# A fused transformer layer on eight cores: order of the first loads, and where three pairs of feed-forward chunks are quantised

## The edit

The scales and four chunks (0 and 1, then 2 and 3) are loaded in front of the keys; chunks 4 and 5 are issued behind the context, no longer behind piece 3. The context comes in halves of the keys (rows 0 to 127, 128 to 255) for two sequences at a time, and its product waits for each half. The ratios of the scales and pairs 0 and 1 are worked out in the head, around the softmax; pair 2 in steps 0 to 4; pair 3 in steps 6 to 11. Pieces 4 and 5 are loaded after units 1 and 2 have begun, and pieces 2 to 6 are shifted inside the steps, 2 in step 2 and 3 in step 4.

```diff
-        POINT_STEP = {2: 4, 5: 5, 8: 6, 10: 7, 12: 8, 14: 9, 16: 10, 18: 11, 21: 12, 23: 13, 25: 14}
-        LOAD_UNIT = {2: 6, 4: 7, **{2 * i - 10: i for i in range(SLOTS, 17)}, 23: 17}
+        POINT_STEP = {2: 2, 4: 3, 6: 4, 8: 5, 9: 6, 10: 7, 12: 8, 14: 9, 16: 10, 18: 11, 21: 12, 23: 13, 25: 14}
+        LOAD_UNIT = {1: 4, 2: 5, 4: 6, 5: 7, **{2 * i - 10: i for i in range(SLOTS, 17)}, 23: 17}
...
-        FF_SIZE_STEP = {2: 4, 3: 5, 6: 6, 8: 7, 15: 8, 19: 9}
-        FF_SCALE_STEP, FF_FLOOR_STEP, FF_ROUND_STEP = {4: 2, 11: 3, 23: 4}, {5: 2, 13: 3}, {0: 1, 7: 2, 16: 3}
-        FF_CAP_STEP, FF_LAST_STEP = {1: 1, 8: 2, 17: 3}, {1: 1, 9: 2, 17: 3}
+        FF_SIZE_STEP = {0: 5, 4: 6, 5: 7, 15: 8, 17: 9}
+        FF_SCALE_STEP, FF_FLOOR_STEP, FF_ROUND_STEP = {0: 2, 6: 3, 23: 4}, {1: 2, 7: 3}, {2: 2, 9: 3}
+        FF_CAP_STEP, FF_LAST_STEP = {3: 2, 10: 3}, {4: 2, 11: 3}
@@ sync
-            def load_ctx(b):
-                sp.dma_start(CN[:, b], ctx[b, 0:KH * P, :].rearrange("(h p) d -> p h d", p=P)).then_inc(ctx_in[b], 16)
+            def load_ctx(T, h, half):
+                b = QB * T + 2 * half
+                sp.dma_start(CN[:, b:b + 2, h], ctx[b:b + 2, h * P:(h + 1) * P, :].rearrange("b p d -> p b d")).then_inc(ctx_in[T][h], 16)
...
+            sp.dma_start(SQ[:], s_qkv).then_inc(scales_in, 16)
+            sp.dma_start(SO[:], s_o).then_inc(scales_in, 16)
+            load_ff(0)
+            load_ff(1)
             sp.dma_start(WqT, wq_t.rearrange("(k p) d -> p k d", p=P)).then_inc(wq_in, 16)
-            load_ff(0)
...
             sp.dma_start(Wk, wk.rearrange("(k p) d -> p k d", p=P)).then_inc(wk_in, 16)
-            load_ff(1)
-            for b in range(B):
-                load_keys(b)
-            sp.dma_start(SQ[:], s_qkv).then_inc(scales_in, 16)
-            sp.dma_start(SO[:], s_o).then_inc(scales_in, 16)
-            sp.dma_start(CL[0:B], ctx[:, KH * P, :]).then_inc(last_in, 16)
-            for b in range(QB):
-                load_ctx(b)
             load_ff(2)
             load_ff(3)
+            for b in range(QB):
+                load_keys(b)
             for b in range(QB, B):
-                load_ctx(b)
+                load_keys(b)
+            sp.dma_start(CL[0:B], ctx[:, KH * P, :]).then_inc(last_in, 16)
+            for T in range(NT):
+                for h in range(KH):
+                    load_ctx(T, h, 0)
+                    load_ctx(T, h, 1)
+            load_ff(4)
+            load_ff(5)
             sp.wait_ge(piece_in[3], 16)
-            for c in range(FF_SLOTS, NFF):
+            for c in range(6, NFF):
                 load_ff(c)
@@ tensor
-            def attend(T):
+            def attend_last(T):
                 pe.wait_ge(pt_ready, T + 1)
                 pe.wait_ge(qb_ready, 1)
                 pe.wait_ge(last_in, 16)
-                for j in range(QB):
-                    pe.wait_ge(ctx_in[QB * T + j], 16)
                 pe.matmul(ps[:, AV_BANK[T]], PTX[0:B, T, KH * P:KH * P + P], CL[0:B], start=True, ...)
+            def attend(T):
                 for h in range(KH):
+                    pe.wait_ge(ctx_in[T][h], 32)
                     for j in range(QB):
...
             turn_p(0)
+            attend_last(0)
+            turn_p(1)
             attend(0)
-            turn_p(1)
+            attend_last(1)
             attend(1)
@@ vector
+            ratios()
             ff_scales(0)
...
             ff_last(0)
-            ratios()
+            ff_scales(1)
+            ff_floor(1)
...
             finish_x(1)
-            ff_scales(1)
+            ff_rounded(1)
             residual_x(0)
             ln_apply(2, 0, x1n_ready)
+            ff_capped(1)
+            ff_last(1)
             residual_x(1)
...
             zero_point(1)
-            ff_floor(1)
-            zero_point(2)
-            zero_point(3)
@@ scalar
             for m in range(KC):
+                if m == 2:
+                    ff_sizes(2)
                 act.wait_ge(qt_done, m // 2 * 2 + 2)
...
+            ff_sizes(3)
...
             exp_x(1)
-            ff_sizes(2)
-            ff_sizes(3)
             p_turned(1)
             x1_high(0)
+            ff_sizes(4)
             x1_high(1)
@@ gpsimd
-            po.wait_ge(ctx_in[5], 16)
+            po.wait_ge(ctx_in[1][0], 32)
             load_piece(0)
             load_piece(1)
+            root(2)
+            root(3)
             load_piece(2)
             load_piece(3)
-            root(2)
-            root(3)
-            load_piece(4)
-            load_piece(5)
```

More of the change, by code:

```diff
@@ L228, in build @@
          i_step, i_scaled, last_scaled, i_clip, i_ready, last_ready, i_tr, z_ready, d_done, y_ready) = [sem(n) for n in names.split()]
-        ctx_in = [sem(f"ctx_in{b}") for b in range(B)]
+        ctx_in = [[sem(f"ctx_in{T}_{h}") for h in range(KH)] for T in range(NT)]
         keys_in = [sem(f"keys_in{T}") for T in range(NT)]
```

## The program it belongs to

```python
x = x + xattn(layernorm(x), ctx)        # one head, 257 keys a sequence; scores, softmax, attn @ ctx
x = x + attn(layernorm(x))              # 32 query heads, 8 kv heads, 4-bit weights with group scales, rope, causal
x = x + ffn(layernorm(x))

def _mx_quant(x, mbits):                # weights: mbits=1, activations: mbits=3; blocks of 32
    xb = x.reshape(s[:-1] + (s[-1] // 32, 32))
    amax = max(abs(xb), axis=-1)
    scale = exp2(floor(log2(amax)) - 2)
    return (_quant_elem(xb / scale, mbits) * scale).reshape(s)

def ffn(x):                             # 512 -> 1376 -> 512
    gate, up = _mx_linear(x, w_gate), _mx_linear(x, w_up)
    return _mx_linear(silu(gate) * up, w_down)
```

## Baseline

| what | value |
|---|---|
| time, median of 3 (lowest to highest) | 257.98 us (256.73 to 259.21) |
| profiled execution: its time, its span | 257.5 us, 255.7 us |
| spans of the eight cores | 247.4 to 255.7 us |
| busy: VectorE, TensorE, ScalarE | 195.9, 174.9, 154.4 us |
| ScalarE's size pass waits for chunks (four loads) | 16.5 us |
| bytes by the DMA engines | 35.60 MB, 139 GB/s on average |

### Profiler output for the unedited kernel

One profiled execution on the slowest core, in us unless ns is written; L12 is line 12 of the kernel. 1 busy time (PEld: TensorE's weight loads), 2 busy tenths in 40 slices (PEclk: granted clock), 3 DMA queues, 4 the chain that ended last, 5 costly groups with the idle time before them and its releaser, 6 DMA issues.

```text
span 255.7 us, 4204 instructions; the slowest of 8 cores (247.4 to 255.7 us)
## 1 busy us (share of the span) xinstructions
PE 174.9 (68%) x1606; PEld 112.7 (44%) x1606; DVE 195.9 (77%) x323; ACT 154.4 (60%) x367; POOL 25.8 (10%) x41
## 2 busy tenths in 40 slices
PE   0497943873802767887897589697677969809954
PEld 0386821122502434654565357465445646604422
DVE  0406986558572899979999992799997999685993
ACT  2124203302607999889989983974599969851431
POOL 0200000222000000000000000000000000020770
PEclk9999996577785899799999967779999979956999
DMA  6899999689999368444487405950999000500002
GB/s 155 250 327 331 319 329 304 215 122 147 178 209 324 93 103 255 80 79 82 85 201 192 84 0 87 147 97 4 153 206 204 7 0 16 101 0 0 0 0 85
DMA packets 27587, 35.60 MB, mean 139 GB/s; under 512 B 18472, under 2 KB 18856, under 8 KB 27568
## 3 DMA queue, kind: packets, MB, share of 16 engines
q1 hardware_dynamic: 24688, 24.85, 34.4%
q0 software_dynamic: 2880, 10.49, 25.1%
HBM read 40.97 MB, written 0.52 MB: 162 GB/s over the span
## 4 chain that ended last, share of the span: by engine, by line
DVE 33%; DMA 17%; PE 15%; ACT 13%; SPq 12%; issue 7%; POOL 2%; POOLq 1%; DVEq 0%
DMA region<-ctx 7%; DMA WR<-pieces 6%; DVE region L809 6%; PE ps L552 6%; ACT ps L1034 5%; DMA FA<-ff 4%; SPq L358 4%; DVE FI L691 4%; DVE region L851 3%; SPq L360 3%; ACT ps L1096 3%; PE ps L505 3%; DVE FM L682 2%; PE ps L585 2%; ACT region L1049 2%
## 5 line engine op out<-in xcount | busy, mean ns | idle before, releaser
L479 PE MATMUL ps<-lnT,WR 128*128 128x256 f16 x384 | 58.6, 297 | 33.3 <-ACT ps L1034 27.8
L1034 ACT ACTIVATE ps<-ps,RQ 128x256 f32<-128x256 f32 x144 | 59.0, 629 | 3.4 <-PE ps L479 3.3
L479 PEld LDWEIGHTS ps<-lnT,WR 128*128 128x128 f16 x384 | 35.1, 104 | 55.3 <-ACT ps L1034 47.5
L552 PE MATMUL ps<-region,WR 128*128 128x256 f16 x256 | 34.8, 285 | 9.5 <-DVE ps L884 6.9
L1096 ACT ACTIVATE ps<-ps,RO 128x256 f32<-128x256 f32 x90 | 34.9, 535 | 7.9 <-PE ps L552 7.6
L552 PEld LDWEIGHTS ps<-region,WR 128*128 128x128 f16 x256 | 24.0, 102 | 19.7 <-issue 12.9
L1049 ACT ACTIVATE region<-ps,SQ 128x256 f32<-128x256 f32 x48 | 23.9, 635 | 10.5 <-PE ps L479 10.5
L988 ACT ACTIVATE FT<-FA 128x1408 bf16<-128x1408 bf16 x12 | 17.8, 1484 | 16.5 <-DMA FA<-ff 16.5
L1155 POOL DMA_DIRECT2D WR<-pieces x20 | 11.1, 556 | 141.8 <-PE ps L479 101.5
L809 DVE TENSOR_TENSOR region<-region,CT 128x512 f32<-128x512 f32 x32 | 20.4, 682 | 6.4 <-ACT region L1049 6.4
L691 DVE TENSOR_TENSOR FI<-FA,FI 128x1408 f16<-128x1408 f32 x12 | 18.9, 1619 | 0.1
(11 more groups left out here) (115 smaller groups left out, 253.2 us busy)
## 6 DMA issues: line engine op xcount, KB each, us to landing
WR<-pieces POOLq DMA_DIRECT2D x20, 512.0 KB, 6.4
FA<-ff SPq DMA_DIRECT2D x12, 704.0 KB, 12.2
region<-ctx_t SPq DMA_DIRECT2D x8, 514.0 KB, 16.6
region<-ctx SPq DMA_DIRECT2D x8, 512.0 KB, 16.3
WR<-wq_t SPq DMA_DIRECT2D x1, 1024.0 KB, 8.5
WR<-wk SPq DMA_DIRECT2D x1, 1024.0 KB, 12.3
X<-x SPq DMA_DIRECT2D x1, 512.0 KB, 5.6
out<-region SPq DMA_DIRECT2D x2, 256.0 KB, 2.0
```

Source lines behind the costliest of these rows:

```text
L479: mm = pe.matmul(ps[:, PROJECT_BANK[b], m * TOK:(m + 1) * TOK], w, lnT[:, z, g], start=(g == 0 and m == 0 and z == 0), stop=(z == 1), skip ...
L552: mm = pe.matmul(ps[:, bank, n % 2 * TOK:(n % 2 + 1) * TOK], w, CX[:, z, h], start=(h < 2 and n % 2 == 0 and z == 0), stop=(z == 1), skip_ ...
L1034: ins = act.activation(at, at, ACT.Identity, scale=RQ[:, g, 2 * u + m:2 * u + m + 1])
```

## Expected

The head up to the second layer norm was taken as bound by transfers. Sum: 258 - 5 (removed wait) - 0.5 (context by halves) - 1 (steps 11 to 17) + 1.5 (clock, denser stretches) = 253.0 us, range 247.5 to 257.5.

## Measured

New time over old: 0.9738, so faster.

| | before | after |
|---|---|---|
| time, median (lowest to highest), 4 runs each | 257.36 us (255.65 to 259.21) | 250.51 us (249.46 to 251.38) |
| profiled execution: its time, its span | 257.5, 255.7 us | 250.98, 249.2 us |
| median span of the eight cores | 250.3 us | 246.8 us |

The ratio is 0.9738, 95% interval 0.968 to 0.9796: faster by 6.9 us. Between the slowest cores of the two profiled executions it is 6.5 us, between their median cores 3.5 us: the spans lie from 247.4 to 255.7 us before (core 1 is the slowest), from 244.2 to 249.2 us after (core 2). Executions in which the cores of one die were clearly slower than those of the other count in the medians given here and in the experiments, and not in the ratios.

A forecast was written before the change was run, and what follows sets the result against it.

The forecast's parts named there:

- The removed wait, counted at 5 us net: Step 2: ScalarE's 9.68 us wait for the fifth chunk goes, others replace it; step 5 starts near 81 to 82 us.
- The third pair in front of piece 2, about 10 us of VectorE: Early steps: piece 2 is converted only behind the third pair's scale, floor and rounding, about 10 us of VectorE.
- The first unit 0.5 us sooner: Head: context by halves leaves 1.5 us of matmuls behind the last block; pieces sharing with chunks cut the gain to 0.5.
- "Costs nothing" for the ratios and the second pair, moved into the head: Head: this work fills idle VectorE time before the context lands and costs nothing there.
- 1 us from 13 us of VectorE work taken out of steps 11 to 17: Steps 11 to 17: VectorE loses 13 us, but ScalarE is as full; one 1.4 us size pass counted, 1 us net.
- 1.5 us against for a lower clock and denser stretches: No single place: lower granted clock and denser stretches were set against the gains, 1.5 us slower.

## Looking back

### Why the prediction was right, and where it was off

The prediction was 253.0 us, a range of 247.5 to 257.5 and a chance of 0.72 for faster by over 1%; measured were 250.51 us, from 257.36. The main cause is the one it named. In the kernel before, the queue issued the fifth chunk of feed-forward weights only when the fourth piece of attention weights had landed, and ScalarE, in whose order that chunk's size pass came early, stood for it: 9.68 us on the slowest core. With the two loads of chunks 4 and 5 issued early in the kernel before, and nothing else changed, that wait was gone on all eight cores and the time was 250.15 us, from 258.2 us on the same chip: the whole gain of the large change. With that hold put back, and the new head kept, the time was 260.33 us.

- **The removed wait, counted at 5 us net: right in kind, and the term that was mis-sized.** The prediction expected step 5 near 81 to 82 us instead of 87. It began at 79.2 on the slowest core, 86.7 before: 7.5 us. The new waits were shorter than counted. Chunk 5, wanted in step 0, had landed; chunk 6 held ScalarE 2.2 us. On the median core the step came 4.2 us sooner, so the 7.5 us are partly those of the one core on which the old wait was longest.
- **The third pair in front of piece 2, about 10 us of VectorE: right.** It took 9.8 us, from 63.48 to 73.26, and held TensorE for 2.55 us. The prediction named this chain and chunk 6's landing and left open which of them sets step 5. They lay on top of each other: with the hold of chunk 6 taken away, nobody waited for the chunk, and the time was 251.35 us, no faster.
- **The first unit 0.5 us sooner: about right, 0.8 us on the median core.** Behind the last block of the context 1.4 us of matmuls were left (50.09 to 51.46 us); the prediction counted 1.5. It put the landing of that block near 49 us, which is another block's, the one that the loads of the pieces waited for; the last one landed at 51.9 us on that core. The sum doesn't use it.
- **"Costs nothing" for the ratios and the second pair, moved into the head: right at the place it was said of.** With the new head alone and chunk 4 held again, the first unit's matmul came at 59.1 us on the median core, 61.6 before. What the prediction left out is what the new order of loads does to the held chunk: the wait for chunk 4 grew to between 9.5 and 12.0 us on every core, and the kernel was slower than before.
- **1 us from 13 us of VectorE work taken out of steps 11 to 17: wrong.** From unit 8's output to unit 20's the median core took 46.5 us before and about 48 after. This pair of kernels also differs in the granted clock, but with that pair (chunks 6 and 7) put back into its late steps in the changed kernel the same stretch took 47.2 us and the kernel 249.26 us, no slower. VectorE had been busy 19.12 and 19.71 us of 20 there, and giving it 7.9 us of rest in one stretch brought nothing.
- **1.5 us against for a lower clock and denser stretches: of about the right size.** From unit 8's output to the end the median core took 145.3 us before and 146.5 after, the slowest 145.9 and 148.6. How much of this is the clock was not isolated.

The prediction was near the mark in part because errors cancelled: 2.5 us too little for the wait and 1 us too much for VectorE's relief. It also read one core alone. The wait for chunk 4 was 2.5 to 9.7 us by core, 5.5 at the median, and longest on the very core that set the time; after, chunk 6 is waited for 0 to 2.2 us. So in the two profiled executions the slowest core won 6.5 us and the median core 3.5 us. That one pair overstates the difference. Over the executions that the ratios count, on one chip, the two early loads alone took the median core's span from 251.7 to 246.5 us on average and the slowest core's from 255.8 to 248.5: some 70% of the gain are the median core's too. Which core is the slowest changed from one execution to the next.

In this kernel loads on the SyncE queue delayed loads on GpSimd's. With the hold of chunk 6 taken away, chunks 6 and 7 were issued from 42.5 us on, no longer from about 68, and piece 3, issued on GpSimd's queue at 56.8 us, landed at 72.1 us on the median core; in the changed kernel it was issued at 57.3 and landed at 68.2. The chunk loads themselves took from 4.2 to 15.2 us from issue to landing on the slowest core of the kernel before, and 10.78 us for the one that was issued behind piece 3 with two more pieces under way. By that the trace agrees with the Trainium skill, "DMA: Bandwidth & Descriptors", section "Issuing engines are not separate DMA queues", by which transfers started from different engines run on the same 16 DMA engines and interleave.

### What to carry to other kernels

Where a load is held back by the landing of another one and its consumer stands early in the order of a shared engine, move the issue first: two early loads, three lines, brought what the whole change brought, and the rearrangement of the head and of three pairs added nothing that the times show (250.15 and 250.51 us). A high busy share of an engine (VectorE at 19.7 of 20 us) doesn't prove that taking work from it gains time: with the work put back the time was no longer. And before a wait is counted as won, look for what ends just behind it: removing chunk 6's wait alone brought nothing that the times show, since a VectorE chain ended at the same place. Look at all cores, and at more than one execution, before a wait is sized: its length differed nearly fourfold between the cores of one execution, and the slowest core was another one in the next.

### What the runs showed of the hardware

In the profiled execution of the kernel after the granted clock split the cores into two groups. The answer on all cores:

```profile
core 0: 244.2 us, clock 0.901
...
core 2: 249.2 us, clock 0.795
core 3: 245.6 us, clock 0.796
...
core 6: 244.9 us, clock 0.880
```

In the profiled execution of the kernel before all cores had 0.854 to 0.905; after, four had 0.79 to 0.80. But the change can't be what brought this about: of the seven executions of the kernel before beside the experiments, six had two to six cores between 0.78 and 0.81, and their times were no longer for it (256.25 us with six such cores, 256.34 with none). From 90 to 110 us the four low cores of the kernel after were granted 0.81 and the other four 1.00. A stretch at 0.67, as on core 2 from 130 to 150 us, had spent part of its time at 0.50 (from 129 to 132 us, for one), the lower of the two levels of 1.2 and 2.4 GHz, with TensorE 18.25 us of 20 busy, against 13.71 us at 0.98 in the kernel before.

What the low clock costs is not settled. Core 3 at 0.796 ended only 0.7 us after core 6 at 0.880. Over the three executions of the kernel after that the ratio counts, though, the low cores took 247.3 us on average and the others 245.1, and the slowest core was a low one each time. In six executions of the kernel before the two groups took 251.5 and 252.1 us, and the slowest core was a low one once. That is a comparison of cores, and no run changed the clock alone. What made the clock fall on these cores was not found.
